# Two token transfers of 4 KB a partition, and another order of the first TensorE, ScalarE and GpSimd steps in a hybrid layer on eight cores

## The edit

The tokens come in two transfers of eight tiles rather than four of four; the column table is issued by SyncE behind the first of them rather than by ScalarE. On TensorE the seven fillers and the first turn stand ahead of the products on the column table, and the products for the bias of the step size join these. ScalarE scales the first tiles before it copies `Wm`, and copies the first bias row later. The high part of `WxR` is copied by GpSimd rather than ScalarE, and its low part made earlier on VectorE. The memsets of `Sb`, `wp`, `wT`, `down_bias` and the making of `sel_r` come later on GpSimd.

```diff
@@ -339,13 +339,12 @@
 
         @block.sync
         def _(sp):
-            for g in range(2):
-                sp.dma_start(x[:, 4 * g:4 * g + 4, :], x_win[:, 4 * g:4 * g + 4, :]).then_inc(x_in[g], 16)
+            sp.dma_start(x[:, 0:NT // 2, :], x_win[:, 0:NT // 2, :]).then_inc(x_in[0], 16)
+            sp.dma_start(cols[:, :], cols_d).then_inc(col_in, 16)
             sp.dma_start(wx[:, :], wx_d).then_inc(wx_in, 16)
             sp.dma_start(rows[:, :], rows_d.partition_broadcast(P)).then_inc(row_in, 16)
             sp.dma_start(conv_bias[:, :], bias_d[0:DI].partition_broadcast(P)).then_inc(row_in, 16)
-            for g in range(2, NG):
-                sp.dma_start(x[:, 4 * g:4 * g + 4, :], x_win[:, 4 * g:4 * g + 4, :]).then_inc(x_in[g], 16)
+            sp.dma_start(x[:, NT // 2:, :], x_win[:, NT // 2:, :]).then_inc(x_in[1], 16)
             sp.dma_start(wzbc[:, :], wzbc_d).then_inc(wzbc_in, 16)
             sp.dma_start(gu_raw[:, :, :], gu_d).then_inc(gu_in, 16)
             sp.dma_start(WoT[:, :, :], wo_d).then_inc(wo_in, 16)
@@ -394,13 +393,6 @@
                 ins = pool.memset(half_tiles(tap)[:, :, 0:NB, 0:PAD - tap].bitcast(F32), 0.0)
             ins.then_inc(heads_zero, 1)
             pool.memset(brow[:, :].bitcast(F32), 0.0).then_inc(heads_zero, 1)
-            link(pool.memset(sel_r[:, :, :].bitcast(F32), 0.0))
-            for at in (0, E):
-                ins = pool.affine_select(out=sel_r[:, :, :], in_=sel_r[:, :, :].bitcast(F32), compare_op=ALU.not_equal,
-                                         fill=1.0, base=-at, pattern=[[-1, E], [0, P]], channel_multiplier=1)
-                if at == 0:
-                    link(ins)
-            ins.then_inc(sel_made, 1)
             power(lr[:, 0:4], lv[:, 0:4], 4, (ln_var, ln_rstd), 1)
 
             def offsets(k, g):
@@ -426,6 +418,8 @@
             pool.wait_ge(bias_in, 16)
             vb = bias[:, BIAS["v"][0]:BIAS["v"][1]].rearrange("p (h d) -> p h d", d=AD)
             pool.tensor_tensor(vb, vb, row("hsc")[0:1, :].unsqueeze(2).to_broadcast([1, AH, AD]), ALU.mult).then_inc(vw_made, 1)
+            pool.wait_ge(wx_in, 16)
+            pool.tensor_copy(WxR[:, HI, :], wx[:, :]).then_inc(wxr_hi, 1)
             power(lr[:, 8:12], lv[:, 8:12], 4, (ln_var, ln_rstd), 3)
             power(lr[:, 12:16], lv[:, 12:16], 4, (ln_var, ln_rstd), 4)
             offsets(1, 3)
@@ -441,10 +435,6 @@
                         parity(laR[:, a, :].bitcast(F32), g).unsqueeze(3).to_broadcast([P, NOWN, NPAIR, CH]),
                         tri[:, :].unsqueeze(1).unsqueeze(1).to_broadcast([P, NOWN, NPAIR, CH]),
                         ALU.mult).then_inc(A2_ready, 1)
-            pool.memset(Sb[:, :, :, :, :], 0.0).then_inc(sb_zero, 1)
-            pool.memset(wp[:, :, :, :, :].bitcast(F32), 0.0).then_inc(zeroed, 1)
-            pool.memset(wT[:, :].bitcast(F32), 0.0).then_inc(zeroed, 1)
-            pool.memset(down_bias[:, :].bitcast(F32), 0.0).then_inc(zeroed, 1)
 
             pool.wait_ge(res_coef, 1)
             for t in range(NOWN):
@@ -458,6 +448,17 @@
                 ins = pool.tensor_copy(half_tiles(tap)[:, :, NB:, 0:PAD - tap],
                                        hT[:, :, :, BEFORE + tap:BEFORE + PAD].bitcast(F32))
             ins.then_inc(heads_own, 1)
+            pool.memset(Sb[:, :, :, :, :], 0.0).then_inc(sb_zero, 1)
+            pool.memset(wp[:, :, :, :, :].bitcast(F32), 0.0).then_inc(zeroed, 1)
+            pool.memset(wT[:, :].bitcast(F32), 0.0).then_inc(zeroed, 1)
+            pool.memset(down_bias[:, :].bitcast(F32), 0.0).then_inc(zeroed, 1)
+            link(pool.memset(sel_r[:, :, :].bitcast(F32), 0.0))
+            for at in (0, E):
+                ins = pool.affine_select(out=sel_r[:, :, :], in_=sel_r[:, :, :].bitcast(F32), compare_op=ALU.not_equal,
+                                         fill=1.0, base=-at, pattern=[[-1, E], [0, P]], channel_multiplier=1)
+                if at == 0:
+                    link(ins)
+            ins.then_inc(sel_made, 1)
 
             pool.wait_ge(xb_ready, 4)
             for g in range(2):
@@ -507,7 +508,6 @@
         @block.scalar
         def _(act):
             act.dma_start(taps_row, taps_d.unsqueeze(0)).then_inc(taps_in, 16)
-            act.dma_start(cols[:, :], cols_d).then_inc(col_in, 16)
             act.dma_start(win_dt[:, :], wdt_d).then_inc(dt_in, 16)
             act.dma_start(bias[:, :], bias_d.unsqueeze(0)).then_inc(bias_in, 16)
 
@@ -517,12 +517,6 @@
 
             act.preload_act_table_set("natural_log_exp_and_others")
 
-            act.wait_ge(wm_psum, 1)
-            copy(Wm[:, :], pS[0:H, 0:H], wm_made)
-            act.wait_ge(bias_in, 16)
-            act.wait_ge(heads_zero, 2)
-
-            copy(brow[0:1, 0:DI], bias[:, 0:DI], brow_hi)
 
             def scaled(k, g):
 
@@ -533,6 +527,8 @@
                 ins.then_inc(h_scaled, 1)
 
             scaled(0, 0)
+            act.wait_ge(wm_psum, 1)
+            copy(Wm[:, :], pS[0:H, 0:H], wm_made)
             def rounded_taps(half):
                 act.wait_ge(wtap_made, 2 - half)
                 k = slice(half * TAPS // 2, (half + 1) * TAPS // 2)
@@ -556,6 +552,10 @@
 
             act.wait_ge(h0_lo, 2)
             copy(hown[:, :], pT[0][:, TOK:], hown_ready, col("gin"))
+            act.wait_ge(bias_in, 16)
+            act.wait_ge(heads_zero, 2)
+
+            copy(brow[0:1, 0:DI], bias[:, 0:DI], brow_hi)
 
             for tap in range(PAD):
                 n = CH - (PAD - tap)
@@ -589,7 +589,6 @@
             scaled(1, 3)
             rounded(2)
             rounded(3)
-            copy(WxR[:, HI, :], wx[:, :], wtap_hi)
 
             def fir_activated(u):
                 act.wait_ge(fir_done, u + 1)
@@ -751,7 +750,7 @@
                 dve.wait_ge(dve_step, mark(ins))
 
             def stats(g):
-                dve.wait_ge(x_in[g], 16)
+                dve.wait_ge(x_in[g // 2], 16)
                 for i in range(4 * g, 4 * g + 4):
                     ins = dve.bn_stats(bst[:, i, :], x[:, i, :])
                 link(ins)
@@ -845,11 +844,13 @@
             stats(3)
             steps_in(HALVES, 1)
             normalize(2)
-            log_rates(HALVES, 1)
             dve.wait_ge(const_made, 2)
 
             dve.tensor_copy(tri[0:CH, :], upto_half[0:CH, 0:CH])
             dve.tensor_copy(tri[CH:, :], upto_half[CH:, CH:]).then_inc(tri_made, 1)
+            dve.wait_ge(wxr_hi, 1)
+            dve.tensor_tensor(WxR[:, LO, :], wx[:, :], WxR[:, HI, :].bitcast(F32), ALU.subtract).then_inc(wtap_lo, 1)
+            log_rates(HALVES, 1)
             dve.wait_ge(la_ready, 1)
             own = logA[:, OWN_T * H:(OWN_T + NOWN) * H]
             link(dve.tensor_copy(laR[:, HI, :], own))
@@ -872,8 +873,6 @@
             dve.tensor_scalar(guba[:, :], col("gub"), GLU_ALPHA, None, ALU.mult).then_inc(gub_made, 1)
             dve.tensor_scalar(gub1[:, :], col("gub"), 1.0, None, ALU.add).then_inc(gub_made, 1)
 
-            dve.wait_ge(wtap_hi, 3)
-            dve.tensor_tensor(WxR[:, LO, :], wx[:, :], WxR[:, HI, :].bitcast(F32), ALU.subtract).then_inc(wtap_lo, 1)
             biased(2)
 
             def filtered(u):
@@ -1327,24 +1326,23 @@
                 c = slice(half * TAPS * DI // 2, (half + 1) * TAPS * DI // 2)
                 pe.matmul(pX[half][:, :], ones_r[0:1, :].bitcast(F32), taps_row[:, c], start=True,
                           stop=True).then_inc(taps_psum, 1)
+            pe.wait_ge(ident_made, 1)
+            keep_busy(7, ident[:, :], ident[:, :])
+            turn(0)
             pe.wait_ge(col_in, 16)
             n = H // KI
             wdt = col("wdt").rearrange("p (k r) -> p k r", k=KI)
             for k in range(KI):
-                ins = pe.matmul(pS[0:H, k * n:(k + 1) * n], wdt[:, k, :], headmean[:, :], start=True, stop=True)
-            ins.then_inc(wm_psum, 1)
-            pe.wait_ge(ident_made, 1)
-            keep_busy(7, ident[:, :], ident[:, :])
-            turn(0)
-            turn(1)
-            pe.wait_ge(dt_in, 16)
-            pe.wait_ge(wm_made, 1)
-            pe.matmul(pS[:, H:2 * H], win_dt[:, :], Wm[:, :], start=True, stop=True)
+                pe.matmul(pS[0:H, k * n:(k + 1) * n], wdt[:, k, :], headmean[:, :], start=True, stop=True)
             for k in range(KI):
                 at = COLS["bdt"][0] + k
                 ins = pe.matmul(pS[:, 2 * H + k * n:2 * H + (k + 1) * n], cols[:, at:at + 1].to_broadcast([P, P]),
                                 headmean[:, :], start=True, stop=True)
-            ins.then_inc(wc_psum, 1)
+            ins.then_inc(wm_psum, 1)
+            turn(1)
+            pe.wait_ge(dt_in, 16)
+            pe.wait_ge(wm_made, 1)
+            pe.matmul(pS[:, H:2 * H], win_dt[:, :], Wm[:, :], start=True, stop=True).then_inc(wc_psum, 1)
             first_tile()
             conv_tile(0, 1, group=0)
             pe.wait_ge(hT_ready, 1)
```

(4 more changed lines are left out.)

## The program it belongs to

```python
x = L0_attn_a_hidden                      # 4 x 512 x 128
x = x + ssm(layernorm(x)); x = x + ffn(layernorm(x))
x = x + attention(layernorm(x)); x = x + ffn(layernorm(x))

def ssm(hidden, ...):
    h = rms(hidden) * g_in
    z, x, Bf, Cf, dt_raw = split(h @ W_in.T)
    x = silu(causal_conv(x, conv_w, 4 taps) + conv_b)
    dt = dt_raw @ W_dt.T + b_dt
    dt_h = softplus(dt.reshape(B, S, 8, 32).mean(-1))
    logA = dt_h * -exp(A_log)
    # chunks of 64 tokens: decayed products inside a chunk, states across chunks
    y = (intra + inter + x * D) * silu(z)
    return hidden + (rms(y) * g_out) @ W_out.T
```

## The kernel as it stood

| | |
|---|---|
| time before, median of 3 runs | 114.94 us (114.73 to 115.23) |
| profiled execution | 115.65 us, span 113.9 us on the slowest core (cores 110.7 to 113.9) |
| TensorE (PE) busy | 102.1 us, 90% of the span |
| VectorE (DVE) / ScalarE (ACT) / GpSimd (POOL) busy | 78.6 / 55.1 / 34.2 us |
| transfers | 4.29 MB; 55, 81, 109, 240, 345 GB/s in the first five of 40 slices |
| one token transfer, issue to landing | 256 KB, median 8.9 us |
| column table | 27.5 KB, 8.4 us |

### Profiler output for the unedited kernel

One profiled execution on the slowest core, in us unless ns is written; L12 is line 12 of the kernel. 1 busy time (PEld: TensorE's weight loads), 2 busy tenths in 40 slices (PEclk: granted clock), 3 DMA queues, 4 the chain that ended last, 5 costly groups with the idle time before them and its releaser, 6 DMA issues.

```text
span 113.9 us, 2296 instructions; the slowest of 8 cores (110.7 to 113.9 us)
## 1 busy us (share of the span) xinstructions
PE 102.1 (90%) x849; PEld 90.9 (80%) x849; DVE 78.6 (69%) x235; ACT 55.1 (48%) x130; POOL 34.2 (30%) x68
## 2 busy tenths in 40 slices
PE   0925999999699999999999899999999969999991
PEld 0305989999399996789987788899989968889991
DVE  0349669969789899988056774699546684667962
ACT  0304468993606498804133362999014111159900
POOL 6983051859920440400600141005041000300320
PEclk9999999999999999999999999999999999999999
DMA  2866996000000000000000000000000000000001
GB/s 55 81 109 240 345 321 249 11 6 3 0 3 0 6 0 0 0 6 0 0 0 0 6 0 0 0 9 0 0 0 0 6 0 0 0 0 0 6 0 46
DMA packets 2255, 4.29 MB, mean 38 GB/s; under 512 B 538, under 2 KB 1218, under 8 KB 2116
## 3 DMA queue, kind: packets, MB, share of 16 engines
q1 hardware_dynamic: 1936, 4.04, 12.8%
q10 hardware_dynamic: 308, 0.11, 0.4%
HBM read 4.01 MB, written 0.13 MB: 36 GB/s over the span
## 4 chain that ended last, share of the span: by engine, by line
PE 55%; DVE 22%; ACT 10%; DMA 7%; issue 3%; ACTq 0%; DVEq 0%
PE stateEven L1294 8%; DMA cols<-in_cols 7%; PE convB L1187 5%; PE convA L1187 4%; PE small L1550 3%; PE stateOdd L1550 3%; DVE xc L886 3%; ACT wgu L563 3%; PE convC L1451 2%; PE stateEven L1267 2%; DVE res L868 2%; PE stateOdd L1187 2%; ACT h L532 1%; PE small L1182 1%; DVE xc L883 1%
## 5 line engine op out<-in xcount | busy, mean ns | idle before, releaser
L376 POOL TENSOR_TENSOR lr<-lv,minus_half 128x1 f32<-128x1 f32 (+1 forms) x10 | 7.6, 756 | 20.5 <-DVE lv L1002 15.7
L1294 PE MATMUL stateEven<-WxT 128*128 128x256 f32 x59 | 9.2, 295 | 0.0
L494 POOL TENSOR_SCALAR xc<-xc 128x512 f32<-128x512 f32 x4 | 3.3, 815 | 18.4 <-ACT xc L693 18.4
L756 DVE BATCH_NORM_STATS2 bst<-x 128x6 f32<-128x128 f32 x16 | 3.5, 280 | 6.6 <-DMA x<-in_x 6.5
L1294 PEld LDWEIGHTS stateEven<-WxT 128*128 128x128 f32 x59 | 7.8, 192 | 0.2
L1187 PE MATMUL convA<-WxT,hT 128*128 128x256 f32 x48 | 7.8, 293 | 0.0
L1187 PEld LDWEIGHTS convA<-WxT,hT 128*128 128x128 f32 x48 | 6.4, 189 | 0.0
L1073 DVE TENSOR_TENSOR xc<-xc,xs 128x512 f32<-128x512 f32 (+1 forms) x10 | 5.7, 584 | 0.3
L1187 PE MATMUL convB<-WxT,hT 128*128 128x256 f32 x36 | 5.6, 295 | 0.0
L439 POOL TENSOR_TENSOR A<-laR,tri 128x512 fp32r<-128x512 f32 x4 | 4.5, 1161 | 1.2 <-DVE laR L856 1.2
L1550 PE MATMUL small<-wdn,xc 128*128 128x128 f32 x32 | 4.9, 275 | 0.0
(11 more groups left out here) (347 smaller groups left out, 319.1 us busy)
## 6 DMA issues: line engine op xcount, KB each, us to landing
x<-in_x SPq DMA_DIRECT2D x4, 256.0 KB, 8.9
gu_raw<-in_gu SPq DMA_DIRECT2D x1, 1024.0 KB, 12.5
wzbc<-in_wzbc SPq DMA_DIRECT2D x1, 640.0 KB, 11.6
wdn<-in_dn SPq DMA_DIRECT2D x1, 512.0 KB, 12.7
attw<-in_att SPq DMA_DIRECT2D x1, 256.0 KB, 10.0
wx<-in_wx SPq DMA_DIRECT2D x1, 128.0 KB, 8.4
conv_bias<-in_bias SPq DMA_DIRECT2D x1, 128.0 KB, 10.1
WoT<-in_wo SPq DMA_DIRECT2D x1, 128.0 KB, 12.3
```

What stands on the lines that cost most here:

```text
L376: pool.tensor_tensor(dst, src, minus_half[:, 0:n], ALU.pow).then_inc(done[1], 1)
L494: pool.tensor_scalar(up[:, e, :], up[:, e, :], GLU_LIMIT + 1.0, 1.0 - GLU_LIMIT, ALU.min, ALU.max).then_inc(clip_ready, 1)
L756: ins = dve.bn_stats(bst[:, i, :], x[:, i, :])
L1294: pe.matmul(where[:, 0:rows.shape[1]], weights, rows, start=True, stop=True)
```

## Timing with the edit

Run time went up by 2.1%.

The changed kernel took 117.8 us (median of 4 runs, 116.36 to 117.92) against 115.09 us for the kernel before beside it: a ratio of 1.0213, with a 95% interval of 1.0149 to 1.0278. It is slower. (The ratio leaves disturbed runs out, so it isn't quite the quotient of the medians.)

The account below looks back on a forecast made before the run. The head was taken to wait for transfers, not TensorE, and the place near 30 us for memsets holding VectorE. 114.9 - 1.1 - 0.8 = 113.0, lowered to 112.8 us for undisturbed first statistics; range 111.3 to 114.6.

Parts of the forecast that it names:

- the sum: Whole kernel: 114.9 less 1.1 for the head less 0.8 near 30 us gives 113.0, lowered to 112.8 us.
- the first turn starts near 11.5: Head: eight tiles land near 6.3, statistics to offsets take 3.5 us, scaling 1.63; first turn near 11.5, before about 13.2.
- The forecast gain of 1.1 us for the head: Head, second turn: 1.4 us gained, less 0.3 for ScalarE's bias copy that now follows the first products.
- TensorE is nearly dense behind both places, so most reaches the end: After the head and the place near 30 us: most of the gains, 1.1 and 0.8 us, shortens the total.
- The term near 30 us: Near 30 us: memsets hold VectorE, delaying the remainder's product, TensorE idle 0.8 to 1.2 us; about 0.8 should go.
- The strongest way to the other side: Head and filters: eight tiles land near 9 us, second turn late, memsets stop VectorE's filters: 115.8 us; chance of slower 0.10.

## Looking back

### Why the prediction was wrong

The prediction was 112.8 us, faster; the kernel took 117.8 us, a ratio of 1.021 to before.

**The main cause, which the sum had no term for, is TensorE's clock.** In both kernels seven fillers (dummy products ahead of the first work) take the same 3.35 us, and TensorE begins at the slower of two paces. Before, they stood behind the products on the column table and ran up to the first turn (TensorE's transposition of four tiles), within 0.3 us, and the quick pace followed soon. The change puts them ahead of the wait for the table, where they start between 6.4 and 6.9 us and end between 9.8 and 10.2, and TensorE idles for 0.8 to 2.4 us until the scaled tiles are there. The quick pace then comes later: a group of three products of 256 columns takes 0.99 us in place of 0.60, on the slowest core past 22 us, and the way from the first tile to the third turn takes 8.7 to 11.8 us in place of 7.9 to 8.9. With nothing but the fillers moved ahead of that wait, which left an idle of 2.1 us behind them on every core, the kernel before rose to 117.5 us, 1.0245 times its time. In the changed kernel with the table's products put behind the second turn, seven fillers gave 117.18 us and twelve 113.81 us on the same chip: 3.4 us for the five. With five more fillers and nothing else the change took 115.73 us.

The granted clock agrees where the traces have it. It reads 0.50 (1.2 GHz) beside groups of 0.99 us. Its first record, at 1.00, stands at 11.7 to 15.2 us on four cores of before and at 19.2 on a fifth, and at 18.2 to 25.1 us on six cores of the changed kernel; the other cores have none. The Trainium skill, "TensorE: Matmul & The Clock Gate" (What's actually happening), says that the array's clock is held at half by default and is released by activity; the durations here agree, with a first turn of 1.11 us on all cores of the changed kernel, behind seven fillers and an idle, and of 0.60 to 0.66 us on all cores with twelve. The same page of the Trainium skill (Seeing it yourself) also warns that the trace's events for this clock can't be fully trusted; here the slowest core of the changed kernel is the one whose first record comes at 25.1 us, and until then its views show 1.00 beside groups of 0.99 us.

What exactly puts the quick pace off stays open. Twelve fillers both fill the idle and run until the quick pace has come or is near, and these runs do not part the two: behind twelve, an idle of 0.6 to 1.0 us did no harm, while behind seven one of 0.5 us was followed by a fall to 0.50. Nor is an idle always needed: core 3 of the kernel before had none ahead of its first turn and was still slow until 19 us (8.9 us to the third turn).

**The step "the first turn starts near 11.5" held, and the next one didn't.** The eight tiles landed at 6.7 us where 6.3 was estimated, on the slowest core, whose first turn began at 11.38. But the prediction took it that the first tile would follow as soon after the turn as before. The change also puts four products on the column table between the first and the second turn, and ScalarE's copy of the step-size matrix, which waits for them, ahead of its copies of the tap weights and of the turn. ScalarE waited 2.33 us there, and from the first turn to the first tile it took 4.2 us on every core where it had taken 2.2 to 3.2. About 0.9 us of that is the slow pace again, for with twelve fillers in this order it was 3.3. The forecast gain of 1.1 us for the head came to 0.3 between the slowest cores. With those products put behind the second turn and the twelve fillers kept, the kernel took 113.81 us, 1.9 below the changed kernel with twelve fillers alone; with seven fillers the same move left it at 117.18 us, so this is the second cause and not the first. With both mended, the rest of the change is worth 0.6% (0.9938 of the time before), where the prediction had 2%.

**The step "TensorE is nearly dense behind both places, so most reaches the end" failed.** It counted busy time as if it ran at one speed. The engine was dense after the first tile in both kernels, and on the slowest core the same dense work took 3.9 us longer.

**The term near 30 us paid nothing in the changed kernel, and half of its mechanism was wrong.** The prediction counted 0.8 us for making the remainder (the low part of `WxR`) earlier and the memsets later. From the third turn to the first product with the remainder it did go from 7.1 to 5.6 us on seven cores. But with only the fillers moved, and remainder and memsets in their old places, it was 5.6 to 5.7 us as well: TensorE came so late that nothing was left to wait for. Of the 3.9 us lost in the first tiles, some 1.5 come back here in either kernel, which leaves the 2.1 to 2.4 us by which both are slower. Where TensorE ran at its quick pace, with twelve fillers and the table's products behind the second turn, the way was 5.8 us, 1.3 less than before, so there the term was real and larger than forecast. With the memsets put back in that kernel it stayed 5.8 us, and the time was 0.9921 times that of before against 0.9938: the early remainder alone brings it. That memsets of GpSimd hold VectorE is right: in that kernel the instruction of two elements took 0.57 to 0.60 us with the memsets moved and 2.02, up to their end, with them back. The Trainium skill, "SBUF — State Buffer" (SBUF: two separate sides), calls the port pair that VectorE and GpSimd share an exclusive lock, and the trace agrees. It just wasn't what TensorE waited for once the remainder had been made.

**The forecast read one core.** The page before shows the core on which the table landed last, at 9.77 us. On three others the table's products started near 6.7 us and the first turn at 10 us; there the change had nothing to win, and their first turns came later, at 10.7 to 12.1 us, since eight tiles land later (5.9 to 7.5 us) than four did (4.2 to 6.4).

The strongest way to the other side was put down to late tiles and moved memsets, at 115.8 us; neither came about: the tiles landed by 7.5 us on every core, and VectorE's three filter steps behind the moved memsets took 1.52 us as before.

### What to carry to other kernels

In this kernel seven fillers with an idle of half a microsecond or more behind them left the first tiles slow for a stretch on every core, and twelve, with the table's products behind the second turn, did not. Whoever moves fillers, or removes the wait behind them, should look for the idle that follows, and compare the duration of one and the same product group before and after, since the record of the clock may not show it. A wait that shrinks later in a kernel may have shrunk only because the engine came to it late. When a wait is taken from the head of an engine's list, look where it goes: a small copy that waits for a late product holds up every copy written behind it. And when the time is that of the slowest of eight cores, a head set by transfers is read on all of them.

### What had not been expected

With seven fillers and the table's products behind the second turn, core 2 had reached the quick pace at its first turn; after an idle of 1.2 us ahead of that turn and one of 0.35 us behind it came some ten microseconds at the lower clock, in which TensorE was nearly always busy. How long the slow pace lasted differed from core to core in one run: from the first tile to the third turn the changed kernel's cores needed 8.70 to 11.77 us for the same products. In the changed kernel with twelve fillers alone, every core waited some 1.16 us before the first tile; two fell to the lower clock after it and six did not. Windows of its cores 2 and 0 over the same microsecond, with these columns: window, its length, TensorE's busy time and instructions, granted clock, share of the DMA engines, GB/s.

```profile
16.00:17.00 1.00, 1.00 (x7) 0.50 0.99 350
```

```profile
16.00:17.00 1.00, 1.00 (x12) 1.00 0.71 239
```

Seven products at the granted clock 0.50 stand against twelve at 1.00, with TensorE busy all the time in both. What decides between two cores after the same idle was not tried; the two that fell are the two on which the quick pace had come last, at 11.8 us, only with the end of the fillers, which took 5.3 to 5.5 us there and 4.3 to 5.0 on the other six. The row of granted clocks is a witness only where the trace holds a record: without one it shows 1.00, as on the slowest core of the changed kernel, where a group took 0.99 us.
